# Triple-gate attention on 16 images: six transposed tiles, three folds for each other tile, and eight VectorE additions in the last image

### Which function is being tuned?

```python
def _zpool(z):
    return jnp.stack([z.max(axis=1), z.mean(axis=1)], axis=1)
def _gate(z, w, b):
    return jax.nn.sigmoid(_conv7(_zpool(z), w, b))     # 7x7, padding 3
mean = x.mean(axis=(0, 2, 3), keepdims=True)
var = x.var(axis=(0, 2, 3), keepdims=True)
x_norm = (x - mean) * jax.lax.rsqrt(var + EPS)
x_norm = x_norm * bn_w.reshape(1, -1, 1, 1) + bn_b.reshape(1, -1, 1, 1)
x1 = jnp.transpose(x_norm, (0, 2, 1, 3))
o1 = jnp.transpose(_gate(x1, wH, bH) * x1, (0, 2, 1, 3))
x2 = jnp.transpose(x_norm, (0, 3, 2, 1))
o2 = jnp.transpose(_gate(x2, wW, bW) * x2, (0, 3, 2, 1))
o3 = _gate(x_norm, wS, bS) * x_norm
out = (o1 + o2 + o3) / 3.0
return x + gamma * out
```

### What was edited?

In phase 1 six tiles are transposed by TensorE instead of five, and GpSimd folds each of the other ten three times, so that VectorE always reduces 256 elements; a fold now asks that all but the last of the earlier reductions be done, in the first fold of an image too. `gates_sb` holds two transposed tiles instead of one. In the last image the gate rows for a group of two tiles are fetched three units sooner (with a wait for TensorE's last reading of the buffer). VectorE adds units 10, 13, ..., 31 (eight of them) instead of 9, 13, ..., 29 (six); from the unit behind the last gate stack on, the product of such a unit goes to `turn_ps` in PSUM, the addition reads it from there, and ScalarE's wait for the product's former buffer is for the product instead of for the addition.

```diff
--- before.py
+++ after.py
@@ -55,10 +55,11 @@
     BANDS = 3 * 2 * TAPS
     FLIPS = -(-BANDS // 4)
     IDENTS = 11
-    GROUP = (1, 4, 7, 10, 13)
+    GROUP = (1, 4, 6, 9, 11, 14)
     FOLDED = [k for k in range(TILES) if k not in GROUP]
-    GROUPED = (8, 6, 6, 6, 6)
-    COPIES = {GROUP[1] + 1: (0, 1), GROUP[3] + 1: (2, 3), GROUP[4] + 2: (4,)}
+    GROUPED = (6, 6, 4, 6, 4, 6)
+    COPIES = {GROUP[1] + 1: (0, 1), GROUP[3] + 2: (2, 3), GROUP[5] + 1: (4, 5)}
+    assert (TILES - len(GROUP)) % 2 == 0
     assert sum(GROUPED) == UNITS
     WIDE = TPX // P
     SLICES = P // ROWS
@@ -85,6 +86,8 @@
     S_ROWS = {4 * g - 4: g for g in range(1, GROUPS) if g != GROUPS // 2}
     S_ROWS.update({step: 0 if part == UP else GROUPS // 2 for step, part in FIRST_S.items()})
     assert all(s >= 4 * g - 4 for s, g in S_ROWS.items() if g)
+    S_ROWS_LAST = {4 * g - 7 if 4 * g > 7 else 0: g for g in range(1, GROUPS) if g != GROUPS // 2}
+    S_ROWS_LAST[min(FIRST_S)] = GROUPS // 2
     POOLS_BACK, POOLS = min(S_MAX) + 1, range(11, 14)
     H_CONV = {15 + n: range(2 * TAPS * n // 5, 2 * TAPS * (n + 1) // 5) for n in range(5)}
     H_SIGMOID = max(H_CONV) + 1
@@ -94,7 +97,8 @@
 
 
     TAIL, TAIL_SLOTS = 8, 6
-    DVE_ADDS = range(TAIL + 1, 2 * TILES, 4)
+    DVE_ADDS = range(TAIL + 2, 2 * TILES, 3)
+    APART = max(STACK_NEW.keys() & set(range(UNITS - LEAD, TAIL + 6))) + 1
     assert TAIL % 2 == 0 and TAIL > UNITS - LEAD + 1
 
     with ExitStack() as ctx:
@@ -138,7 +142,7 @@
         folded = scaled[:, :, :].rearrange("p b (f r w) -> p b f r w", f=HALVES, w=W // 2)
         fold2 = cmax_b[:, :, :, :, :].rearrange("p f b r c -> p f (b r c)")
         folded2 = fold2.rearrange("p b (f r w) -> p b f r w", f=HALVES, w=W // 4)
-        grouped = [normed[:, 0, 1, t * C:(t + 1) * C] for t in range(4)] + [gates_sb[:, C:2 * C]]
+        grouped = [normed[:, 0, 1, t * C:(t + 1) * C] for t in range(4)] + [gates_sb[:, C:2 * C], gates_sb[:, 2 * C:3 * C]]
         h_total = normed[:, 1, 1, TPX - C:TPX]
         square_junk = pix[:, :, :].rearrange("p b q -> p (b q)").bitcast(F32)
         hmax = normed[:, 1, 0, 0:HALVES * W].rearrange("p (f w) -> p f w", w=W)
@@ -260,6 +264,14 @@
                 return normed[:, slot // 2, slot % 2, :]
             return scaled[:, s % 2, :]
 
+        def apart(s, last):
+
+            return last and s in DVE_ADDS and s >= APART
+
+        def product_unit(s, last):
+
+            return turn_ps[:, :, :].rearrange("p b q -> p (b q)") if apart(s, last) else scaled_unit(s, last)
+
         def dve_adds(s):
 
             return sum(d < s for d in DVE_ADDS)
@@ -287,13 +299,6 @@
         def folds(n, i):
 
             return n * len(FOLDED) + i
-
-        def third(i):
-
-            return i % 2 == 0
-
-        def thirds(n, i):
-            return n * ((len(FOLDED) + 1) // 2) + (i + 1) // 2
 
 
         OUT_ROWS = {UP: slice(0, H // 2), LOW: slice(H // 2, H)}
@@ -365,8 +370,12 @@
                     if s == POOLS_BACK and not last:
                         sp.wait_ge(ws_conv, half_count(j, LOW) + 1)
                         pools_back(after)
-                    if s in S_ROWS and not (last and S_ROWS[s] == 0):
+                    if s in S_ROWS and not last:
                         spread_gate_s(j + 1 if S_ROWS[s] == 0 else j, S_ROWS[s])
+                    if s in S_ROWS_LAST and last:
+                        g = S_ROWS_LAST[s]
+                        sp.wait_ge(gates_ready, unit(j, 2 * g - 2, 0) if g > 1 else unit(j, 0, 0))
+                        spread_gate_s(j, g)
                     if goes(LEAVE_S, s, False, last):
                         leave_gate_s(gate_image(j, LEAVE_S[s]), LEAVE_S[s])
                     r, f = divmod(s, HALVES)
@@ -493,17 +502,16 @@
                         add_h(n - 1)
                     pool.wait_ge(loaded[k], 16 * (n + 1))
                     if not (first and i < 2):
-                        pool.wait_ge(fold_used, folds(n, i) - (i > 0))
+                        pool.wait_ge(fold_used, folds(n, i) - 1)
                     px = image[:, k].rearrange("p f (r w) -> p f r w", w=W)
                     pool.tensor_tensor(folded[:, b], px[:, :, :, 0:W // 2], px[:, :, :, W // 2:W],
                                        ALU.add).then_inc(fold_ready, 2 * HALVES if k - 1 in GROUP else HALVES)
                     pool.wait_ge(fold_ready, tile(n, k + 1) * HALVES)
                     pool.tensor_tensor(folded2[:, b], folded[:, b, :, :, 0:W // 4],
                                        folded[:, b, :, :, W // 4:W // 2], ALU.add).then_inc(fold2_ready, 1)
-                    if third(i):
-                        pool.wait_ge(fold2_ready, folds(n, i + 1))
-                        pool.tensor_tensor(folded2[:, b, :, :, 0:W // 8], folded2[:, b, :, :, 0:W // 8],
-                                           folded2[:, b, :, :, W // 8:W // 4], ALU.add).then_inc(fold3_ready, 1)
+                    pool.wait_ge(fold2_ready, folds(n, i + 1))
+                    pool.tensor_tensor(folded2[:, b, :, :, 0:W // 8], folded2[:, b, :, :, 0:W // 8],
+                                       folded2[:, b, :, :, W // 8:W // 4], ALU.add).then_inc(fold3_ready, 1)
 
             sweep1(0, True)
             with pool.Fori(1, N) as n:
@@ -600,7 +608,7 @@
                     if k in COPIES:
                         first_t, last_t = COPIES[k][0], COPIES[k][-1]
                         act.wait_ge(w_grouped, n * UNITS + sum(GROUPED[:last_t + 1]))
-                        to = grouped[4] if first_t == 4 else normed[:, 0, 1, first_t * C:(last_t + 1) * C]
+                        to = gates_sb[:, C:3 * C] if first_t == 4 else normed[:, 0, 1, first_t * C:(last_t + 1) * C]
                         act.activation(to, turn_ps[:, first_t // 2 % 2, 0:len(COPIES[k]) * C], ACT.Identity
                                        ).then_inc(grouped_out, 1)
                 act.wait_ge(h_summed, tile(n + 1, 0) * HALVES)
@@ -690,6 +698,8 @@
                     act.wait_ge(c_maxed, tile(N, 0))
                     act.wait_ge(w_maxed, tile(N, 0))
                     act.wait_ge(c_summed, unit(N, 0, 0))
+                elif apart(before, last):
+                    act.wait_ge(gated, dve_units(j, before, last) + 1)
                 elif last and before in DVE_ADDS:
                     act.wait_ge(dve_added, dve_adds(before) + 1)
                 elif not (first and before < 0) and on_pool(before % UNITS, last and before >= 0):
@@ -797,12 +807,9 @@
                         dve.wait_ge(w_turned, n)
                     if k not in GROUP:
                         i = FOLDED.index(k)
-                        if third(i):
-                            dve.wait_ge(fold3_ready, thirds(n, i) + 1)
-                        else:
-                            dve.wait_ge(fold2_ready, folds(n, i + 1))
+                        dve.wait_ge(fold3_ready, folds(n, i + 1))
                         dve.tensor_reduce(wsum[:, :, k * ROWS:(k + 1) * ROWS],
-                                          folded2[:, i % 2, :, :, 0:W // 8 if third(i) else W // 4], AX.X, ALU.add
+                                          folded2[:, i % 2, :, :, 0:W // 8], AX.X, ALU.add
                                           ).then_inc(fold_used, 1)
 
                 dve.wait_ge(max_step, tile(n, TILES) * HALVES)
@@ -891,7 +898,11 @@
                 dve.wait_ge(gates_ready, unit(j, r, f) + 1)
                 dve.wait_ge(scaled_ready, unit(j, r, f) + 1)
                 unit_px = scaled_unit(2 * r + f, last)
-                dve.tensor_tensor(unit_px, gates_ps[:, f, :], unit_px, ALU.mult).then_inc(gated, 1)
+                if apart(2 * r + f, last):
+                    dve.wait_ge(w_stacked, STACKS * (half_count(j, LOW) + 1))
+                    dve.wait_ge(dve_added, dve_adds(2 * r + f))
+                dve.tensor_tensor(product_unit(2 * r + f, last), gates_ps[:, f, :], unit_px, ALU.mult
+                                  ).then_inc(gated, 1)
 
             def steps(j, fill=False, first=False, last=False):
                 for s in range(FILL if fill else 0, UNITS):
@@ -909,7 +920,7 @@
                     if last and s in DVE_ADDS:
                         r, f = divmod(s, HALVES)
                         dve.wait_ge(gated, dve_units(j, s, last) + 1)
-                        dve.tensor_tensor(image[:, r, f, :], image[:, r, f, :], scaled_unit(s, last), ALU.add
+                        dve.tensor_tensor(image[:, r, f, :], product_unit(s, last), image[:, r, f, :], ALU.add
                                           ).then_inc(dve_added, 1)
 
             steps(-1, fill=True)
```

### Where does the old version spend its time?

How to read it: one execution, slowest core, us unless ns; L and a number is a source line. 1 busy time by engine, 2 the same in 40 slices (tenths; PEclk the granted TensorE clock), 3 DMA queues, 4 the chain that set the end, 5 groups by cost and what they waited for, 6 DMA issues and landing times.

```text
span 2546.1 us, 56959 instructions
## 1 busy us (share of the span) xinstructions
PE 1982.2 (78%) x20344; PEld 1398.9 (55%) x20344; DVE 2421.5 (95%) x1730; ACT 1995.3 (78%) x2042; POOL 2242.0 (88%) x1304
## 2 busy tenths in 40 slices
PE   6998998998996777777777777777777777677774
PEld 6988898888884444444444444443443444334341
DVE  7999999999998999999999999999999999999996
ACT  5787787786885788888888788888878888788875
POOL 8999999999996689888898889888888898888978
PEclk9999999999997777776777677777776777767775
DMA  9999999899850599999999999999999999999985
GB/s 327 411 410 410 392 374 385 338 375 377 347 210 14 202 320 317 318 325 313 325 324 313 308 328 321 315 320 315 320 317 314 327 323 309 311 315 314 322 309 226
DMA packets 254637, 810.74 MB, mean 318 GB/s; under 512 B 48378, under 2 KB 59940, under 8 KB 254500
## 3 DMA queue, kind: packets, MB, share of 16 engines
q1 hardware_dynamic: 251096, 802.33, 89.2%
q10 hardware_dynamic: 3404, 6.30, 0.6%
HBM read 532.19 MB, written 276.34 MB: 318 GB/s over the span
## 4 chain that ended last, share of the span: by engine, by line
POOL 44%; DMA 23%; issue 18%; DVE 7%; SPq 4%; PE 2%; ACT 1%; POOLq 1%; ACTq 0%; DVEq 0%
POOL image L550 20%; DMA out<-image 17%; POOL scaled L498 12%; DMA image<-in_x 4%; POOL cmax_b L501 4%; DVE gates_ps L792 3%; POOL gates_sb L544 3%; SPq L311 1%; SPq L383 1%; DVE wmax L867 1%; DVE cmax_b L877 1%; PE conv_ps L1030 1%; DMA via_lines<-a_row_w 1%; POOL z_h L518 1%; DVE scaled L894 1%
## 5 line engine op out<-in xcount | busy, mean ns | idle before, releaser
L550 POOL TENSOR_TENSOR image<-image,scaled 128x1024 f32<-128x1024 f32 x419 | 988.4, 2366 | 185.8 <-DVE scaled L894 185.1
L644 ACT ACTIVATE normed<-image,small 128x1024 f32<-128x1024 f32 x512 | 632.1, 1236 | 200.7 <-DMA image<-in_x 151.9
L700 ACT ACTIVATE scaled<-image,small 128x1024 f32<-128x1024 f32 x496 | 612.4, 1235 | 83.1 <-POOL image L550 81.0
L867 DVE TENSOR_REDUCE wmax<-normed 128x16 f32<-128x2048 f32 x256 | 581.4, 2271 | 32.1 <-ACT normed L644 31.1
L1021 PE MATMUL csum_ps<-normed,mean_strip 128*32 128x128 f32 x8192 | 428.9, 345 | 220.4 <-ACT normed L644 201.2
L877 DVE TRANSPOSE_TENSOR_REDUCE cmax_b<-normed 128x64 f32<-128x2048 f32 x256 | 588.9, 2300 | 0.0
L792 DVE SCALAR_TENSOR_TENSOR gates_ps<-image,small,gates_ps 128x1024 f32<-128x1024 f32 x480 | 585.9, 1281 | 0.0
L597 ACT ACTIVATE pix<-image,small 128x2048 f32<-128x2048 f32 x256 | 513.6, 2006 | 45.6 <-issue 14.8
L894 DVE TENSOR_TENSOR scaled<-gates_ps,scaled 128x1024 f32<-128x1024 f32 x421 | 505.6, 1201 | 31.9 <-ACT scaled L700 28.0
L1021 PEld LDWEIGHTS csum_ps<-normed,mean_strip 128*32 128x32 f32 x8192 | 249.9, 133 | 458.9 <-ACT normed L644 366.2
L928 PE MATMUL conv_ps<-ident,image 128*128 128x128 f32 x4096 | 467.2, 274 | 9.6 <-DMA image<-in_x 9.6
(11 more groups left out here) (116 smaller groups left out, 1710.0 us busy)
## 6 DMA issues: line engine op xcount, KB each, us to landing
image<-in_x SPq DMA_DIRECT2D x256, 1024.0 KB, 9.9
out<-image SPq DMA_DIRECT2D x512, 512.0 KB, 5.3
image<-in_x SPq DMA_DIRECT2D x480, 512.0 KB, 5.0
kept_pools<-normed ACTq DMA_DIRECT2D x16, 384.0 KB, 4.4
z_h<-kept_pools SPq DMA_DIRECT2D x32, 128.0 KB, 3.6
pix<-via_s SPq DMA_DIRECT2D x240, 12.0 KB
bands<-via_lines SPq DMA_DIRECT2D x1, 2688.0 KB, 13.3
z_w<-kept_pools SPq DMA_DIRECT2D x16, 128.0 KB, 4.4
```

The source lines that it names most:

```text
L550: pool.tensor_tensor(image[:, r, f, :], image[:, r, f, :], product, ALU.add).then_inc(added, 1)
L644: act.activation(normed[:, k % 2, f, :], image[:, k, f, :], ACT.Identity, scale=col(A, f), bias=col(D, f)).then_inc(normed_ready, 1)
L700: act.activation(scaled_unit(s, last), image[:, r, f, :], ACT.Identity, scale=col(A3, f), bias=col(D3, f)).then_inc(scaled_ready, 1)
L867: dve.tensor_reduce(wmax[:, :, k * ROWS:(k + 1) * ROWS], normed[:, k % 2].rearrange("p f (r w) -> p f r w", w=W), AX.X, ALU.max).then_inc( ...
```

### How long did it take before?

| stretch (us) | PE | DVE | ACT | POOL | granted PE clock | DMA share | GB/s |
|---|---|---|---|---|---|---|---|
| whole span, busy share | 78% | 95% | 78% | 88% | 0.79 | | 318 |
| 100 to 200, busy us | 94.47 | 97.64 | 83.18 | 95.98 | 0.97 | 1.03 | 410 |
| 400 to 500, busy us | 88.39 | 97.78 | 76.32 | 96.06 | 0.93 | 0.93 | 361 |
| 2300 to 2400, busy us | 73.75 | 96.80 | 81.11 | 86.51 | 0.77 | 0.95 | 315 |
| 2480 to 2500, busy us | 12.97 | 12.82 | 10.65 | 14.66 | 0.68 | 0.49 | 188 |
| 2500 to 2520, busy us | 10.81 | 17.76 | 15.71 | 17.70 | 0.50 | 0.54 | 212 |
| 2520 to 2547, busy us | 7.86 | 15.79 | 7.69 | 22.96 | 0.50 | 0.64 | 254 |

### Did it help?

Change in run time: -0.97%.

The changed kernel takes 2513.25 us (median, 2508.64 to 2517.35), the kernel before 2539.42 us in the same comparison: ratio 0.9903, 95% interval 0.9874 to 0.9933. That is 26 us less; the profiled executions, 2546.1 and 2515.5 us long, differ by 30.6 us.

The account below looks back on a forecast made before the run. GpSimd's folds were taken to bound phase 1 and its additions the last image's end; 14 us from phase 1 plus 4 us from the last image make 18 us, from 2538.6 to 2520 us, range 2508 to 2535.

Parts of the forecast that it names:

- Who sets the pace of phase 1: Phase 1: GpSimd sets the pace, its mid-phase folds gapless except one 0.60 us wait an image; 47.0 us an image.
- The size of it: Phase 1: 45.9 us an image, 1.1 us less for each of 16 images, at most 17 us, counted as 14.
- The first image: Phase 1: the first image has other work, so 14 us is counted instead of at most 17.
- VectorE has room: Phase 1, VectorE: five reductions of 679 ns and six of 418 become ten of 418, 1.7 us less an image.
- Its slack at the image's end: Phase 1, TensorE: waits 5.8 us for VectorE at each image's end; some 2 us remain after the change.
- The feared way to a slower kernel: Phase 1, TensorE: clock throttled to 0.85, work 48.0 us an image, about 2551 us; chance of a slower kernel 0.07.
- The last image: Last image: 4 us gained, the new bound being VectorE's gating plus TensorE's spreading.
- GpSimd's additions set the end: Last image: GpSimd's additions, 2595 ns each, set the end before the change.
- giving GpSimd two additions fewer frees 5 us: Last image: VectorE takes 8 of the last 24 additions instead of 6, so GpSimd loses two, 5 us.
- the PSUM product a side effect: Last image: product in PSUM should also shorten VectorE's additions; no separate size given.
- two readers of SBUF beside them: Last image: GpSimd's additions take 2595 ns with two readers of SBUF beside them.

### Why was the prediction right, and by how much its terms were off?

The measured outcome has one main cause: in phase 1 GpSimd's folds set the pace, and the change takes 1.0 us an image off them, 15.5 us in all. With the phase 1 part alone the kernel took 0.9917 of the time before (0.9892 to 0.9942), 17.7 us less by the medians; with the last image's part alone 0.9974 (0.9960 to 0.9988), 5.9 us less.

- **Who sets the pace of phase 1.** The prediction named GpSimd, although VectorE showed the higher busy share (97.8 of 100 us against 96.1), since GpSimd's folds followed each other with a single wait of 0.6 us an image, and with it their distances added up to the measured 47.0 us. That was right. With three folds for all eleven tiles, which shortens VectorE's reductions and lengthens GpSimd's work, an image took 51.0 us.
- **The size of it.** Ten tiles at 4.52 us and 0.7 us for the row sums were forecast as 45.9 us, and 46.0 us came; the sum over the images was put at 14 us and was 15.5. The first image gained nothing (VectorE's reductions at its end start at 64.9 us before and 65.0 after), as forecast. Each of the other 15 gained 1.04 us on average, close to the 1.1 us of the forecast; 15 of them at 1.1 us make 16.5 us, of which the forecast counted only 14.
- **VectorE has room.** Right for this change: VectorE waited for GpSimd for 12.8 us in 300. How little room there was shows when the ten tiles are folded two and three times in turn: GpSimd is freed, VectorE is busy for 99.79% and an image takes 45.2 us, 0.8 us less than in the changed kernel. So moving the sixth tile to TensorE is what pays; the third fold for every tile, looked at by itself, overshoots and hands 0.8 us an image back. The prediction did not see that.
- **TensorE.** Its slack at the image's end was put at some 2 us after the change; the trace has 17.8 us in 6.5 images, 2.7 us each. The feared way to a slower kernel, a lower granted clock, went the other way: the clock rose from 0.93 to 0.98 in mid-phase.
- **The last image.** This term was too small: 4 us forecast, 7.6 us from the last row maximum to the end (68.8 to 61.2 us). That GpSimd's additions set the end was right: once the last gates were made, 14 of them followed each other without a wait for 36.3 us. The step that failed is that giving GpSimd two additions fewer frees 5 us, with the PSUM product a side effect. With the products left in SBUF the 12 additions of that row took 33.8 us, only 2.5 us less, as each took longer; with the products in PSUM the same 12 took 28.4 us. VectorE's additions with both operands in SBUF lengthen GpSimd's. The forecast had put their length down to two readers of SBUF beside them; but with the products in PSUM, and ScalarE's scaling and VectorE's gating still beside them, GpSimd's two groups of additions took 2.36 and 2.44 us each on average, where they had taken 2.45 and 2.60. Two such additions more on VectorE, from four to six within the row, took back part of what two fewer on GpSimd gave: an estimate from the rows is 4.7 us given (two of 2.35 us) and 1.8 us taken back (two times 0.9 us, the 5.4 us that PSUM saves shared among six), 2.9 us in all where 2.5 were measured. For the whole stretch, 5.1 us of the 7.6 came with the products in PSUM (66.3 us without them). With the gate rows fetched as late as before it took 63.9 us, 2.7 us more, since TensorE waited 6.9 us for them again. The two figures overlap and do not add up to shares, and the two additions fewer were not tried alone.
- **The rest.** Of the 30.6 us between the two profiled executions 4.8 lie in the middle of phase 2, where the code is the same; that stretch took from 1570.1 to 1590.7 us in the traces of eight kernels, so it is put down to scatter. Another 2.7 us lie in the statistics (11.2 to 13.1 us in the eight traces) and in the last image's pooling (100.7 to 102.2 us), and no run explains them. The terms that the runs support, 15.5 and 7.6 us, make 23 us, where 18 was forecast and the medians show 26.

The two engines in the last image, first in the kernel before (timeline: start, duration, engine, line):

```profile
2518.32 2.01 DVE L912 TENSOR_TENSOR image<-image,normed 128x1024 f32<-128x1024 f32 x1
...
2519.20 7.97 POOL L550 TENSOR_TENSOR image<-image,normed 128x1024 f32<-128x1024 f32 x3
...
2526.29 1.96 DVE L912 TENSOR_TENSOR image<-image,scaled 128x1024 f32<-128x1024 f32 x1
...
2527.13 3.33 POOL L550 TENSOR_TENSOR image<-image,scaled 128x1024 f32<-128x1024 f32 x1
```

and in the changed kernel:

```profile
2499.26 2.37 POOL L558 TENSOR_TENSOR image<-image,scaled 128x1024 f32<-128x1024 f32 x1
```

```profile
2485.02 1.22 DVE L923 TENSOR_TENSOR image<-turn_ps,image 128x1024 f32<-128x1024 f32 x1
...
2493.25 1.23 DVE L904 TENSOR_TENSOR turn_ps<-gates_ps,normed 128x1024 f32<-128x1024 f32 x1
2494.51 1.22 DVE L923 TENSOR_TENSOR image<-turn_ps,image 128x1024 f32<-128x1024 f32 x1
...
2499.26 1.23 DVE L923 TENSOR_TENSOR image<-turn_ps,image 128x1024 f32<-128x1024 f32 x1
```

Before, the addition on VectorE that began at 2526.29 us took 1.96 us and the GpSimd addition that began under it 3.33 us. Now both begin at 2499.26 us and take 1.23 and 2.37 us. The longer ones have the length that taking turns would give. GpSimd's former addition ended at 2527.17 us and VectorE's at 2528.25, 1.08 us later; GpSimd's next ended 2.21 us after that.

VectorE now needs 9.5 us for six gatings and two additions (one addition from PSUM begins at 2485.02 us, the next but one at 2494.51), and it is VectorE that the chain of waits follows from there to the last unit. GpSimd is hardly less loaded: its four additions in such a round take 9.47 us. The two engines are level here, so these rows leave little to gain from moving further additions between them.

The Trainium skill, page "SBUF — State Buffer", section "Who interferes with whom", says that a VectorE instruction with two inputs in SBUF contends with a GpSimd instruction that reads SBUF, and that one with at most one such input does not (2-port modes aside, which `tensor_tensor` does not have); these rows and the run without PSUM agree with both halves.

### What carries over to other kernels?

Look for the pacemaker by adding up the starts of an engine's work over one period, not by busy share: here an engine at 96% with one wait of 0.6 us in 47.0 set the pace, and one at 98% did not. Before trading work between three engines, work out the period of each of them for each split; the split that only removes work from the pacemaker and adds none to it was the better one here (45.2 against 46.0 us an image). Where VectorE and GpSimd add side by side, put one of VectorE's operands in PSUM: it was worth 5.1 us, against 2.5 us for two additions fewer on GpSimd and the earlier gate rows together.

### What did the runs show of the hardware?

More work on TensorE came with a higher granted clock. In phase 1 TensorE's wait at the image's end was 5.8 us on average before, and the clock fell after it; busy time and clock of the kernel before around such an end (stretch in us, its length, then busy us of PE, PEld, DVE, ACT and POOL with the number of instructions, granted clock, DMA share, GB/s):

```profile
385.00:390.00 5.00, 5.00 (x48) 5.00 (x47) 4.91 (x6) 4.74 (x5) 4.84 (x4) 1.00 1.03 411
390.00:395.00 5.00, 0.88 (x9) 0.64 (x6) 5.00 (x5) 2.09 (x4) 4.84 (x4) 0.99 1.03 410
395.00:400.00 5.00, 4.44 (x19) 3.82 (x20) 4.89 (x6) 0.96 (x3) 4.25 (x4) 0.67 1.02 408
400.00:405.00 5.00, 5.00 (x48) 5.00 (x47) 5.00 (x6) 3.82 (x4) 4.92 (x4) 1.00 0.90 359
```

and of the changed kernel around one of its ends:

```profile
385.00:390.00 5.00, 2.65 (x18) 2.26 (x17) 5.00 (x6) 0.79 (x2) 4.76 (x5) 1.00 1.02 409
390.00:395.00 5.00, 4.87 (x38) 4.20 (x37) 4.89 (x6) 2.86 (x4) 4.84 (x4) 1.00 1.03 410
```

TensorE's timeline there, before and after:

```profile
395.56 0.69 PE L928 MATMUL csum_ps<-ident,wmax 128*128 128x128 f32 x2 [4.68 <-DVE wmax L804]
396.04 3.01 PE L955 MATMUL csum_ps<-normed,gates_sb 128*128 128x256 f32 x8
```

```profile
388.32 0.44 PE L939 MATMUL csum_ps<-ident,wmax 128*128 128x128 f32 x2 [2.35 <-DVE wmax L811]
388.59 1.89 PE L966 MATMUL csum_ps<-normed,gates_sb 128*128 128x256 f32 x8
```

After 4.68 us of waiting the granted clock was 0.67 over the next 5 us, part of it at the lower of the two levels, 1.2 GHz, and eight masked products took 3.01 us; after 2.35 us of waiting the clock stayed at 1.00, which is 2.4 GHz, and the same eight took 1.89 us. So the sixth transposed tile paid back part of its cost on TensorE. The other kernels fit: over the 300 us from 300 to 600 the wait was 52.7 us and the clock 0.90 to 0.91 with three folds for eleven tiles, 36.9 us and 0.92 to 0.93 before, 17.8 us and 0.98 in the changed kernel, 13.3 us and 0.98 to 1.00 with six transposed tiles and two and three folds in turn. The Trainium skill, page "TensorE: Matmul & The Clock Gate", section "What's actually happening", has TensorE at 1.2 GHz when idle and 2.4 GHz when busy; these rows agree.
